# Mode mixing on 32x32 tiles, channel statistics combined on GpSimd, and two matmuls for the column statistics

### What does this kernel compute?

```python
def _L0_conv_ref(x, coeff_real, coeff_imag, proj):     # keeps 32 x 32 Fourier modes
    Wc = einsum('or,rijc->oijc', proj, coeff_real) + 1j * einsum('or,rijc->oijc', proj, coeff_imag)
    x_ft = rfftn(x, axes=(-2, -1))
    out_modes = einsum('bcij,oijc->boij', x_ft[:, :, :32, :32], Wc)
    # all other modes are zero
    return irfftn(out_ft, s=(512, 512), axes=(-2, -1))
def _gn(v, G=16, eps=1e-5): ...                         # groups of 2 channels, over all pixels
x = x + _L0_conv_ref(_gn(x), coeff_real, coeff_imag, proj)   # layer 0
x = x + _L1_conv_ref(_gn(x), weight)                         # layer 1: 5x5 circular conv of the reflect-padded x
```

### Which lines change?

In stage A, `bn_aggr` leaves VectorE: `bn_stats` results of 16 loads (one sample) are kept, and GpSimd combines them in 12 dependent steps and a copy. The first two steps' coefficients are loaded behind the last loads of x, in a buffer that now lives through both stages. In stage M, real and imaginary coefficients lie in two planes over the same partitions, so that a step has three sign passes over 128 partitions in place of twelve over 32, and 256 matmuls of 32 x 32 tiles, added up in pairs, in place of 128 of 64 x 32. The column statistics come from two matmuls, of 512 and 256 columns, and a masked sum on VectorE, in place of 24 matmuls of one column and four copies. In stage C, the 16 small copies `y_one` of the first sample go from ScalarE to VectorE.

```diff
+        coeff_raw = until_c("coeff_raw", [P, 2, 2, M2 * C])
+        coeff_in = [sem(f"coeff_in{i}") for i in range(2)]
+        co = [a.rearrange("r (m k) j c -> k m r (j c)", m=KB) for a in (coeff_re, coeff_im)]
+
+        def load_coeff(sp, ki, r):
+            for m in range(KB):
+                for part in range(2):
+                    sp.dma_start(coeff_raw[m * C:(m + 1) * C, r, part], co[part][ki, m]
+                                 ).then_inc(coeff_in[r], 16)
...
+                    for r in range(2):
+                        load_coeff(sp, r, r)
...
-                    def aggregate(i, u):
-                        dve.wait_ge(bn_done, i * PAIRS + u + 1)
-                        dve.sem_inc(agg_begun, 1)
-                        for ch in range(2):
-                            last = nc.vector.bn_aggr(two_stats[:, u // GPS, 2 * (u % GPS) + ch],
-                                                     bn[:, u % 2, ch].rearrange("p j k -> p (j k)"))
-                        last.then_inc(bn_agg, 1)
-
+                    dve.sem_inc(stats_kept, 2)
                     with dve.Fori(0, B // 2) as i:
                         for u in range(PAIRS):
+                            s, g = u // GPS, u % GPS
                             dve.wait_ge(x_in[u % LOADS], i * (16 * PAIRS // LOADS) + 16 * (u // LOADS + 1))
-                            if u >= 2:
-                                dve.wait_ge(bn_agg, i * PAIRS + u - 1)
+                            if g == 0:
+                                dve.wait_ge(stats_kept, i * 2 + s + 1)
                             for ch in range(2):
                                 for j in range(HB):
-                                    last = nc.vector.bn_stats(bn[:, u % 2, ch, j],
+                                    last = nc.vector.bn_stats(bn[:, s, 2 * g + ch, j],
                                                               x_pair[:, u % LOADS, ch, j * W:(j + 1) * W])
                             last.then_inc(bn_done, 1)
-                            if u:
-                                aggregate(i, u - 1)
-                        aggregate(i, PAIRS - 1)
-                        dve.wait_ge(bn_agg, i * PAIRS + PAIRS)
-                        nc.vector.tensor_copy(chan_stats[:, ds(i * 2, 2)], two_stats[:]).then_inc(stats_kept, 1)
-                        dve.wait_ge(stats_kept, i + 1)
+
+                @block.gpsimd
+                def _(pool):
+                    STEPS = 12
+
+                    def aggregate(i, s):
+
+                        parts = bn[:, s].rearrange("p c j (h k) -> p c (j h) k", k=3)
+                        mean, m2 = parts[:, :, :, 1], parts[:, :, :, 2]
+                        at = [0]
+
+                        def done(ins):
+                            at[0] += 1
+                            ins.then_inc(stats_step, 1)
+                            pool.wait_ge(stats_step, (i * 2 + s) * STEPS + at[0])
+                            pool.sem_inc(stats_waits, 1)
+
+                        def total(values):
+                            done(nc.gpsimd.tensor_tensor(sums[:, :, 0:4], values[:, :, 0:4], values[:, :, 4:8], ALU.add))
+                            done(nc.gpsimd.tensor_tensor(sums[:, :, 4:6], sums[:, :, 0:2], sums[:, :, 2:4], ALU.add))
+                            done(nc.gpsimd.tensor_tensor(sums[:, :, 6:7], sums[:, :, 4:5], sums[:, :, 5:6], ALU.add))
+
+                        pool.wait_ge(bn_done, i * PAIRS + GPS * (s + 1))
+                        pool.sem_inc(stats_waits, 1)
+                        total(mean)
+                        done(nc.gpsimd.tensor_scalar(both[:, :, 0], sums[:, :, 6], 1.0 / SPLITS, None, ALU.mult))
+                        done(nc.gpsimd.tensor_tensor(
+                            mean, mean, both[:, :, 0].unsqueeze(2).broadcast_to([P, C, SPLITS]), ALU.subtract))
+                        done(nc.gpsimd.tensor_tensor(mean, mean, mean, ALU.mult))
+                        done(nc.gpsimd.tensor_scalar(mean, mean, float(W // 2), None, ALU.mult))
+                        done(nc.gpsimd.tensor_tensor(mean, mean, m2, ALU.add))
+                        total(mean)
+                        done(nc.gpsimd.tensor_scalar(both[:, :, 1], sums[:, :, 6], 1.0 / (HB * W), None, ALU.mult))
+                        assert at[0] == STEPS
+                        nc.gpsimd.tensor_copy(chan_stats[:, ds(i * 2 + s, 1)], both[:].unsqueeze(1)
+                                              ).then_inc(stats_kept, 1)
...
+                    with pool.Fori(0, B // 2) as i:
+                        for s in range(2):
+                            aggregate(i, s)
...
-                    for k in range(3):
-                        for b in range(B):
-                            last = small(1, 256 + k * B + b, dev4[:, k, b].rearrange("p m c -> p (m c)"),
-                                         mat[:, MEAN, 0:1])
-                    last.then_inc(from_pe, 1)
+                    nc.tensor.matmul(r_ps[0][:].rearrange("p j r b -> p (j r b)"), mat[:, MEAN],
+                                     dev[:, 0:2].rearrange("p k b c -> p (k b c)"), start=True, stop=True)
+                    nc.tensor.matmul(r_ps[1][:].rearrange("p j r b -> p (j r b)")[:, 0:B * C], mat[:, MEAN],
+                                     dev[:, 2].rearrange("p b c -> p (b c)"), start=True, stop=True
+                                     ).then_inc(from_pe, 1)
                     pe.wait_ge(to_pe, 2)
...
                         for k2 in range(M2):
-                            for m in range(KB):
-                                rows = slice((m % 2) * 2 * C, (m % 2 + 1) * 2 * C)
-                                last = nc.tensor.matmul(
-                                    r_ps[r][m * C:(m + 1) * C, k2].rearrange("p r b -> p (r b)"),
-                                    coeff[rows, r, m // 2, k2],
-                                    signed[rows, r, m // 2, k2].rearrange("p r b -> p (r b)"),
-                                    start=True, stop=True)
+                            for part in range(2):
+                                for m in range(KB):
+                                    rows = slice(m * C, (m + 1) * C)
+                                    last = nc.tensor.matmul(
+                                        r_ps[r][rows, k2].rearrange("p r b -> p (r b)"),
+                                        coeff[rows, r, part, k2],
+                                        signed[rows, r, part, k2].rearrange("p r b -> p (r b)"),
+                                        start=part == 0, stop=part == 1)
...
-                    for m in range(KB):
-                        done(nc.vector.tensor_copy(dev4[:, :, :, m].rearrange("p k b c -> p (k b) c"),
-                                                   dev[:].rearrange("p k b c -> p (k b) c")))
...
-                    done(nc.vector.tensor_copy(col[:].rearrange("p k b -> p (k b)"),
-                                               stat_ps[:, 256:256 + 3 * B]))
+                    own = mat[:, CHAN, 0:C].unsqueeze(1)
+                    flat_ps = [r_ps[n][:].rearrange("p j r b -> p (j r b)").rearrange("p (k c) -> p k c", c=C)
+                               for n in range(2)]
+                    tt(chosen[:, 0:2].rearrange("p k b c -> p (k b) c"), flat_ps[0],
+                       own.broadcast_to([P, 2 * B, C]), ALU.mult)
+                    tt(chosen[:, 2], flat_ps[1][:, 0:B], own.broadcast_to([P, B, C]), ALU.mult)
+                    done(nc.vector.tensor_reduce(col[:].rearrange("p k b -> p (k b)"),
+                                                 chosen[:].rearrange("p k b c -> p (k b) c"), AX.X, ALU.add))
...
-                            for m in range(KB):
-                                src = slice(m * C, (m + 1) * C)
-                                mx = modes_x[src, :, ds((i * 2 + r) * 2 * M2, 2 * M2)].rearrange(
-                                    "p b (r j) -> p j r b", r=2)
-                                re_at, im_at = [slice(((m % 2) * 2 + part) * C, ((m % 2) * 2 + part + 1) * C)
-                                                for part in range(2)]
-                                factor = lambda v, n: vec[src, v].unsqueeze(1).unsqueeze(1).broadcast_to(
-                                    [C, M2, n, B])
-                                nc.vector.tensor_tensor(signed[re_at, r, m // 2], mx, factor(4, 2), ALU.mult)
-                                nc.vector.tensor_tensor(signed[im_at, r, m // 2, :, 0:1], mx[:, :, 1:2],
-                                                        factor(5, 1), ALU.mult)
-                                last = nc.vector.tensor_tensor(signed[im_at, r, m // 2, :, 1:2], mx[:, :, 0:1],
-                                                               factor(4, 1), ALU.mult)
+                            mx = modes_x[:, :, ds((i * 2 + r) * 2 * M2, 2 * M2)].rearrange(
+                                "p b (r j) -> p j r b", r=2)
```

(41 more changed lines are left out.)

### What does the profiler show before the change?

How to read it: one execution, slowest core, us unless ns; L and a number is a source line. 1 busy time by engine, 2 the same in 40 slices (tenths; PEclk the granted TensorE clock), 3 DMA queues, 4 the chain that set the end, 5 groups by cost and what they waited for, 6 DMA issues and landing times.

```text
span 4546.5 us, 155943 instructions
## 1 busy us (share of the span) xinstructions
PE 4243.4 (93%) x60178; PEld 2157.9 (47%) x60178; DVE 4265.2 (94%) x4386; ACT 2128.3 (47%) x3574; POOL 1059.5 (23%) x534
## 2 busy tenths in 40 slices
PE   7999997379999999999999999999999999999999
PEld 3444544234444544444444444444444445444445
DVE  8899987879999999999999999999999999999998
ACT  1222121255555555555555555555555555555554
POOL 0000000023222232223222222322222222323322
PEclk9899997589999999999999999999999999999999
DMA  9799885246666666666666666666666566666665
GB/s 411 316 396 380 356 358 207 65 112 153 157 145 153 155 155 148 149 157 152 148 152 157 155 148 150 154 156 145 154 153 157 145 152 156 152 160 149 156 158 125
DMA packets 372648, 830.51 MB, mean 183 GB/s; under 512 B 70144, under 2 KB 71424, under 8 KB 339328
## 3 DMA queue, kind: packets, MB, share of 16 engines
q1 hardware_dynamic: 372352, 826.53, 64.4%
HBM read 554.66 MB, written 271.58 MB: 182 GB/s over the span
## 4 chain that ended last, share of the span: by engine, by line
DVE 37%; issue 21%; PE 12%; ACT 4%; POOL 3%; DVEq 1%; SPq 1%; ACTq 1%; DMA 0%; POOLq 0%
DVE e_ring L1369 11%; DVE x_ring L1354 10%; PE acc L1060 10%; DVE y L1396 4%; ACT split L1208 4%; DVE y L1404 3%; POOL point L1020 3%; DVE split L1387 2%; PE area L1075 2%; DVE point L1382 1%; DVE point L1374 1%; DVE y L1410 1%; DVE y_src L1314 1%; DVE point L1378 1%; SPq L919 0%
## 5 line engine op out<-in xcount | busy, mean ns | idle before, releaser
L1060 PE MATMUL acc<-split,taps 64*64 64x512 f16 x43104 | 2580.7, 378 | 49.8 <-DVE y L1396 29.8
L1060 PEld LDWEIGHTS acc<-split,taps 64*64 64x64 f16 x43104 | 1296.6, 107 | 1247.7 <-issue 271.9
L1208 ACT ACTIVATE split<-point,cur 128x1032 f16<-128x1032 f32 (+1 forms) x872 | 985.7, 1135 | 760.8 <-POOL point L1020 739.3
L1387 DVE SCALAR_TENSOR_TENSOR split<-point,cur,split 128x1032 f16<-128x1032 f32 (+1 forms) x872 | 1110.3, 1278 | 106.9 <-ACT split L1208 105.5
L295 DVE BATCH_NORM_STATS2 bn<-x_pair 128x6 f32<-128x512 f32 x1024 | 620.0, 678 | 76.7 <-DMA x_pair<-x 48.6
L1008 POOL TENSOR_TENSOR point<-x_ring 128x1032 f32<-128x1032 f32 (+1 forms) x176 | 412.0, 2341 | 1055.8 <-DVE e_ring L1369 856.5
L1354 DVE SCALAR_TENSOR_TENSOR x_ring<-area,cur,x_ring 128x1024 f32<-128x1024 f32 x520 | 650.4, 1277 | 7.9 <-PE area L1075 6.1
L1369 DVE SCALAR_TENSOR_TENSOR e_ring<-x_ring 128x2064 f32<-128x2064 f32 (+2 forms) x353 | 634.0, 1796 | 0.0
L1075 PE MATMUL area<-cols,staged 64*128 64x512 f32 x2080 | 550.9, 632 | 71.0 <-issue 38.4
L1060 PE MATMUL acc<-split,center 64*64 64x512 f16 x8256 | 594.4, 380 | 0.0
L1008 POOL TENSOR_TENSOR point<-e_ring 128x1032 f32<-128x1032 f32 (+1 forms) x176 | 411.2, 2337 | 734.4 <-DVE split L1387 734.4
(11 more groups left out here) (136 smaller groups left out, 2340.2 us busy)
## 6 DMA issues: line engine op xcount, KB each, us to landing
x_ring<-x SPq DMA_DIRECT2D x2056, 128.0 KB, 2.6
x_pair<-x SPq DMA_DIRECT2D x128, 2048.0 KB, 13.6
result<-y SPq DMA_DIRECT2D x2048, 128.0 KB, 2.4
coeff_raw<-coeff_re SPq DMA_DIRECT2D x32, 128.0 KB, 2.8
coeff_raw<-coeff_im SPq DMA_DIRECT2D x32, 128.0 KB, 2.9
x_ring<-x SPq DMA_DIRECT2D x48, 64.0 KB, 2.2
modes_store<-modes_y SPq DMA_DIRECT2D x1, 2048.0 KB, 6.3
y_modes<-modes_store SPq DMA_DIRECT2D x8, 256.0 KB, 3.0
```

The lines of the kernel that those rows point to most:

```text
L1060: last = nc.tensor.matmul(bank[2 * C * c:2 * C * (c + 1), s], lhs, split[rows, k, g_part, c, a:a + W], start=first and a == 0 and n == 0, ...
L1208: nc.scalar.activation(half(ch, k, 0), point_of(ch, k), ACT.Copy, scale=cur[:, ch.par, GAIN:GAIN + 1]).then_inc(hi_ready[k], 1)
L1387: nc.vector.scalar_tensor_tensor(half(ch, k, 1), point_of(ch, k), cur[:, ch.par, GAIN:GAIN + 1], half(ch, k, 0), ALU.mult, ALU.subtract).t ...
```

### How fast was the old version?

| stretch of the span, us | PE busy | DVE busy | ACT busy | PE clock granted | DMA GB/s |
|---|---|---|---|---|---|
| 200 to 400 (stage A) | 187.43 | 175.64 | 44.85 | 0.97 | 356 |
| 700 to 720 (end of stage A) | 18.04 | 19.56 | 4.71 | 1.00 | 419 |
| 770 to 790 (mixing begins) | 4.13 | 19.75 | 0.59 | 0.50 | 107 |
| 810 to 830 (mixing) | 9.45 | 19.75 | 3.23 | 0.59 | 105 |
| 910 to 940 (stage C begins) | 15.62 | 7.77 | 17.71 | 0.67 | 121 |

### Faster or slower?

Run time went up by 1.1%.

The changed kernel takes 4585.82 us (median of 4 runs, 4580.11 to 4591.61) against 4534.03 us (4 runs); the ratio is 1.0112, 95% interval 1.0093 to 1.0131. Forecast was a gain of 62 us; the loss is 42 to 59 us (0.93% to 1.31% of 4534 us).

A forecast was written before the change was run, and what follows sets the result against it. The prediction took VectorE to pace stage A's end and the mixing, with TensorE binding the mixing after the change. Savings of 18 + 8 + 32 + 4 = 62 us gave 4476 us, between 4448 and 4506 us.

The forecast's parts named there:

- Mixing: Mixing steps of stage M: from 10.66 us, bound by VectorE, to 6.5 us, bound by TensorE; eight steps save about 32 us.
- The clock: TensorE in the mixing: longer bursts should lift the clock from 0.59, so a step was taken as 6.5 us.
- Stage A: Stage A, paced by VectorE near its end: 47 us of aggregation taken off VectorE, of which 18 us count as saved.
- Head of stage M: Column statistics: 10.4 us of matmuls and 2.3 us of copies become about 2.5 and 2 us; 8 us saved.
- Start of stage C: First groups of stage C: they lose ScalarE's copies, 4 us saved.
- The case against the forecast: Mixing: small tiles don't overlap, eight steps of 16.1 us lose 44 us against 30 us won elsewhere; 4552 us; slower 0.03.

### Why was the prediction wrong?

The main cause: in the mixing TensorE ran short of instructions. ("Mixing" is the time from stage M's first coefficient transpose to the clearing in `modes_y`; a step has one coefficient load of 1 MB, and the loop takes two steps in each of four passes.) The change doubles the mixing matmuls to 256 a step, each two matmul and two weight-load instructions (the trace has 4096 matmul rows in eight steps), and with that the loop over two steps from about 1040 to about 2070 instructions. A loop of about 1040 was fetched in its first pass and then run from what had been fetched (no instruction packets in the later passes of the run with half the matmuls, bursts without gaps); loops of about 1810 and more were fetched anew in each pass, in the changed kernel 256 instructions each 3.45 to 4.3 us, while TensorE gets through 256 in 1.9 us. The mixing went from 100.9 to 141.2 us, 40.3 us more, where the two spans differ by 36.5 us and the medians by 52 us. With the mixing alone put back the kernel took 4538.85 us against 4539.65 us of the kernel before; with the old matmuls merely issued twice in the kernel before it took 4595.12 us, and the mixing 155.6 us; with half the columns in each matmul it did not move, 4584.11 us.

Point by point:

- **Mixing, forecast 32 us saved; it cost 40.3 us. This is the step that failed.** The step of the sum was TensorE's: I took its pace from a burst of 256 matmul rows in 3.61 us, doubled it to 7.2 us, added 1.7 us of projection and came down to 6.5 us a step for a better clock. That burst, from a later pass of the loop, ran on instructions that were at hand already; it shows how fast they execute, not how fast they can be supplied. The trace of the kernel before had the supply as well, in the first pass of the same loop: 132 rows in 2.00 us, 2.00 us of idle put down to issue, 124 rows. A step's 1024 instructions are four blocks, at 3.7 us each 14.8 us, and with the projection two steps took 34 to 35 us, where VectorE had needed 21.3 us. That VectorE's own share would fall to 4.4 us a step was right, it took 4.1 us: three sign passes over 128 partitions took 1004, 571 and 576 ns, the times of those over 32. It bought nothing, since VectorE then waited 66.1 us for TensorE.
- **The clock.** Longer bursts were to lift it. It stayed: TensorE was idle 40 to 50% of the time (10 to 12 us busy in 20), and 0.50 to 0.59 was granted, as in the kernel before (1.2 GHz, with short rises). With half the matmuls, and no gaps, 0.76 was granted in 768 to 788 us, and 256 matmul rows went through in 2.33 us.
- **Stage A, forecast 18 us saved; no saving shows.** The forecast had the stage paced by VectorE, 5.24 us a load against 5.0 us for its transfer. That was read at the end of the stage, where VectorE was last to finish with each buffer. Over the stage VectorE was not the limit: DMA moved x at about 420 GB/s in most slices of both kernels, 268 MB at 420 GB/s are 639 us, and it slowed where TensorE, in its 14.5 us runs of column matmuls, released no buffer (in 560 to 600 us TensorE was busy for all 40 us in both kernels, and DMA moved 228 GB/s before and 254 GB/s after; the DMA queue's waits for TensorE were up to 18.7 us long before the change, 26.9 us after). The 47 us taken off VectorE became 53 us more of waiting for x. The end of the stage moves more from run to run than by the change: it lay at 749.2 and 739.9 us with the aggregation on VectorE, and between 729.4 and 752.4 us in six traces without. The late ends, 749.2 to 752.4 us, go with a granted clock of 0.96 to 0.97, those of 729.4 to 742.1 us with 0.98 to 1.00; no run set the clock by itself, so this is not shown to be the cause.
- **Head of stage M, forecast 8 us saved: 7.9 us.** Matmuls of 2.1 and 1.1 us and 2.1 us of masked sum stand in place of 10.4 us of matmuls and 2.3 us of copies.
- **Start of stage C, forecast 4 us saved by taking ScalarE's copies off it: 3.4 us.**
- **The case against the forecast** had named 16.1 us a step, by small tiles that don't overlap, and 4552 us. The step came out at 141.2 / 8 = 17.6 us, for another reason: with half the matmuls the same 32 x 32 tiles ran at full pace. That it came near the step is luck. Its time was too low, for one because it still counted 30 us won elsewhere, of which 11 us came in the two short parts.

What stays open: from its first sum to the end, stage C took 3610.8 us in the kernel before and 3610.7 us with the doubled matmuls, 3614.5 to 3618.4 us in the changed kernel and in four runs derived from it, and 3611.0 us in a fifth (that with 244 matmuls a step). So most of them lose 4 to 8 us there, which would be part of why the kernel with the mixing put back does not show its gain of 11 us in the total; no run isolated a cause, and it may be chance. What the medians' 52 us hold beyond the 36.5 us of the two traces is not placed either. How many instructions TensorE keeps for a loop lies between about 1040 and 1810 here and was not narrowed down. No run tried all 256 matmuls a step in a loop of one step, whose body of about 1040 instructions should be kept.

The Trainium skill, "Runtime: NRT & Kernel Launch", section "Instruction fetch mechanics", gives TensorE a store of 2048 instructions, and says that a taken branch whose target is outside a window of two blocks forces a fetch. The measurements lie between, and they decide: a body of about 1040 instructions, more than two blocks, was not fetched again, and one of about 1810, fewer than 2048, was.

### What carries over to other kernels?

Before splitting matmuls into smaller tiles, count the instructions of the loop they stand in, weight loads and the two rows of each float32 matmul included: many short matmuls can be bound by instruction supply, here to 256 instructions each 3.45 us or more, unless the loop body is short enough to stay at hand. Read a burst's pace together with the idle time before it and with the instruction packets of that stretch; idle put down to "issue" after every 128 matmul rows is the sign. And work taken off an engine that waits elsewhere in the same stage saves nothing: compare the whole stage's DMA rate and TensorE's busy time first, not one stretch of it.

### What did the hardware show unexpectedly?

- In the changed kernel's mixing TensorE was supplied with 256 instructions each 3.45 to 4.3 us, in packets of 16.4 KB, and used them up in 1.9 us at the lower clock.
- A loop body of about 1040 TensorE instructions ran its later passes with no instruction packet (with half the matmuls, 768 to 800 us), one of about 1810 was fetched in each (26 packets in 784 to 880 us). So half the matmuls cut the mixing from 141.2 to 52.6 us, an eighth fewer only to 131.0 us.
- Small matmuls of 16 and of 8 columns took the same time, 1.90 and 1.89 us for 128 matmul rows of the trace, at a granted clock of 0.50.
- GpSimd's 12 steps and copy on 16 loads' statistics took 8.6 us from first to last (732.48 to 741.04 us at the end of stage A) and were over before the last 14.5 us of column matmuls, which ended at 750.6 us.
